# The last two heads of an attention on one Trainium2 core: TensorE's instructions in another order, the first sum over partitions one head earlier, Wo behind the last products

## The chip, the cores and the metric

The kernel runs on one core of a Trainium2 chip. The metric is the device time of one execution in microseconds (us). Before the change it was 390.81 us, the median of three runs (390.24 to 394.16).

The engines are written as the profile writes them: PE is TensorE (PEld its weight loads), DVE is VectorE, ACT is ScalarE, POOL is GpSimd, SP is SyncE, which issues the transfers.

## The reference

One layer in three parts, each with a layer norm ahead and a residual behind: a cross-attention of 128 tokens over 2048 context tokens, a Mamba2 block, and a mixture of eight experts. The change touches the end of the attention alone.

```python
def _L0_xattn_ref(query, key, value, Wq, Wk, Wv, Wo):   # query 1x128x512, key = value 1x2048x512
    NUM_HEADS, NUM_KV_HEADS, HEAD_DIM = 32, 8, 16
    rep = 4
    q = (query @ Wq).reshape(b, sq, 32, 16).transpose(0, 2, 1, 3)
    k = (key @ Wk).reshape(b, sk, 8, 16).transpose(0, 2, 1, 3)
    v = (value @ Wv).reshape(b, sk, 8, 16).transpose(0, 2, 1, 3)
    k = jnp.repeat(k, rep, axis=1)
    v = jnp.repeat(v, rep, axis=1)
    scores = jnp.einsum('bhqd,bhkd->bhqk', q, k) * 16 ** -0.5
    probs = jax.nn.softmax(scores, axis=-1)
    out = jnp.einsum('bhqk,bhkd->bhqd', probs, v)
    return out.transpose(0, 2, 1, 3).reshape(b, sq, 512) @ Wo

x = x + _L0_xattn_ref(_layernorm(x), ctx, ctx, Wq, Wk, Wv, Wo)
x = x + _L0_attn_ref(_layernorm(x), ...)     # Mamba2, eight groups
x = x + _L0_ffn_ref(_layernorm(x), ...)      # eight experts, top two
```

## The kernel before

Each engine has a program of its own, written out by hand, and runs it in order; semaphores are the only link between them. No scheduler or planner is involved: the order in the source is the order on the engine.

**One key head of the attention.** There are eight key heads (i = 0 to 7), each with four query heads of 128 tokens, so 512 query columns. The 2048 keys are 16 blocks of 128 (b = 0 to 15).

- `rows(i, s, c)`, L1019, eight per head: scores with the queries on the partitions, two 512-column products. DVE takes their maximum (L701). `maxima_to_rows`, L1029, then lays the eight-part maximum out as two rows in PSUM, and ACT's `take_maxima` (L496) copies them into the operand, so that the second computation of the scores has the maximum taken off.
- `columns(i, s, b)`, L1042, 16 per head: the scores of key block b with the keys on the partitions, one bf16 product of 98 rows and 512 columns. It writes one of three PSUM banks in turn, so for b over 2 it waits until the exponential of block b - 3 has read its bank (semaphore `probs`). The first, b = 0, waits for `take_maxima` (`m_copied`); b = 1 waits for the last exponential of the head before.
- ACT takes the exponential of each block (L514) into one of eight buffers, one instruction of 128x512 per block. Between blocks 3 and 4 it saves the finished products of the head before out of PSUM bank 6 (`save_pv`, L502).
- `product(i, s, grp)`, L1053, four per head: probabilities times values for the four blocks 4 grp to 4 grp + 3, four fp32 products of 32 stationary columns, each in a partition quarter of its own, accumulated in bank 6. Group 0 waits for the exponential of block 4, which stands behind `save_pv` on ACT; the others wait for their last block's.

Heads 0 to 5 run in a loop with `head_rest` and `head_start`, where the `rows` of the next heads stand between the `columns`. `head_rest(6)` follows outside the loop, then the last head by `quarter(i, s, grp)`: two columns, one product, two columns.

**The end of the attention.** Around the last head's quarters stand the steps that turn the saved products into the result:

- `combine(f, js)`, L1155, is the first sum over partitions: for f = 0 of heads 0 to 3 into bank 0, for f = 1 of heads 4 to 6 into bank 3. It needs those heads' `save_pv`, and its banks must be free of row scores. DVE copies each sum to SBUF (L731, L733).
- `by_token(f, n)`, L1164, four transpositions into bank 2; DVE divides by the softmax's denominator (`normalize`, L721 and L723).
- `by_feature(n, ks)`, L1178, transposes back; DVE copies to `xT` (`take_features`, L727).
- `last_by_token`, L1171, is sum and transposition in one for the last head, behind its `save_pv`.
- `project_attention(k)`, L1184, four fp32 products with Wo, accumulated in bank 1; k = 0 and 1 need the first `take_features`, k = 2 the second, k = 3 the third.

The last of these lets DVE add the residual (L747), and the second layer norm begins. PE meanwhile runs 13 products that nobody reads (`keep_warm`, L958) and then waits for the norm.

In the kernel before, the order of this end is: columns 0 and 1, product(6, 3), columns 2 and 3, combine(0), columns 4 and 5, product(7, 0), columns 6 and 7, combine(1), by_token(0), columns 8 and 9, product(7, 1), columns 10 and 11, by_feature(0), by_token(1), columns 12 and 13, project(0), columns 14 and 15, product(7, 2), by_feature(1), product(7, 3), project(1), last_by_token, project(2), by_feature(2), project(3).

Of the kernel before, what the change touches and what calls it, by code (L numbers as in the profile page):

```python
# [29 lines left out]
P = 128  # L30
# [5 lines left out]
KVH = 8  # L36
REP = 4
NKB = SK // P
KCOLS, QCOLS = SK, REP * P
SLOTS = 3  # L40
# [37 lines left out]
def build(nc, d):  # L78
    ctx = ExitStack()
    with ctx:  # L80
# [577 lines left out]
        def _(dve):  # L658
# [59 lines left out]
            def normalize(out, by_head, inverse, denominator, n):  # L718

                dve.wait_ge(otr, n + 1)  # L720
                dve.reciprocal(inverse, denominator).then_inc(onorm, 1)  # L721
                dve.wait_ge(onorm, 2 * n + 1)
                dve.tensor_tensor(out, by_head, inverse.to_broadcast(list(by_head.shape)), ALU.mult).then_inc(onorm, 1)  # L723

            def take_features(n, ks):
                dve.wait_ge(ot_psum, n + 1)
                dve.tensor_copy(xT[:, ks], ps[:, 0, P * ks.start:P * ks.stop].rearrange(  # L727
                    "p (k n) -> p k n", n=P)).then_inc(ot_copied, 1)

            dve.wait_ge(combined, 1)  # L730
            dve.tensor_copy(csb[:, 0], ps[:, 0, :]).then_inc(comb_copied, 1)  # L731
            dve.wait_ge(combined, 2)
            dve.tensor_copy(csb[0:96, 1], ps[0:96, 3, :]).then_inc(comb_copied, 1)  # L733
            tokens = ps[:, 2, :].rearrange("p (r j c) -> p r j c", r=REP, j=4)
            by_kv = [otok[:, 256 * f:256 * f + 256].rearrange("p (j r c) -> p r j c", j=4, r=REP) for f in range(2)]
            rden0 = rden[:, 0:16].rearrange("p (r j o) -> p r j o", r=REP, o=1)
            rden1 = rden[:, 16:28].rearrange("p (r j o) -> p r j o", r=REP, o=1)
            normalize(by_kv[0], tokens[:, :, :, 0:HD], rden0, tokens[:, :, :, HD:HD + 1], 0)
            take_features(0, slice(0, 2))
            normalize(by_kv[1][:, :, 0:3], tokens[:, :, 0:3, 0:HD], rden1, tokens[:, :, 0:3, HD:HD + 1], 1)  # L740
            take_features(1, slice(2, 3))
# [209 lines left out]
        def _(pe):  # L951
# [143 lines left out]
                if turns is not None:  # L1095
                    rows(i + 2, (s + 2) % SLOTS, 2)

            def quarter(i, s, grp, filler=None):

                columns(i, s, 4 * grp)  # L1100
                columns(i, s, 4 * grp + 1)
                if grp in (1, 2):
                    product(i, s, grp - 1)
                elif grp == 0:
                    product(i - 1, (s + 2) % SLOTS, 3)
                if filler is not None:
                    filler(0)
                columns(i, s, 4 * grp + 2)
                columns(i, s, 4 * grp + 3)
                if grp == 3:  # L1110
                    product(i, s, 2)

            pe.wait_ge(const_set, 7)
            n_v = 0
            for c in range(8):
# [26 lines left out]
            with pe.Fori(0, 2) as t:  # L1142
                for u in range(3):
# [1 line left out]
                                            - (KQ_LOADS - KQ_REST) * ((u + 2) % SLOTS == 0))  # L1145
                    head_rest(t * 3 + u, u, turns)
                    head_start(t * 3 + (u + 1), (u + 1) % SLOTS)
            head_rest(KVH - 2, (KVH - 2) % SLOTS)

            def combine(f, js):  # L1150

# [23 lines left out]
            def by_feature(n, ks):  # L1175
                pe.wait_ge(onorm, 2 * n + 2)
                for k in ks:
                    last = pe.transpose(ps[:, 0, P * k:P * k + P], otok[:, P * k:P * k + P], ident)  # L1178
                last.then_inc(ot_psum, 1)
# [6 lines left out]
                    last.then_inc(attn_psum, 1)  # L1186


            i, s = KVH - 1, (KVH - 1) % SLOTS
            pe.wait_ge(row_maxed, 8 * KVH)  # L1190
            quarter(i, s, 0)
            combine(0, (0, 1, 2, 3))
            quarter(i, s, 1)
            combine(1, (0, 1, 2))
            by_token(0, P)
            quarter(i, s, 2)
            by_feature(0, (0, 1))
            by_token(1, 96)
            pe.wait_ge(ld_woa, 16)
            quarter(i, s, 3, filler=project_attention)  # L1200
            by_feature(1, (2,))
            product(i, s, 3)
            project_attention(1)
            last_by_token()
            project_attention(2)
            by_feature(2, (3,))
            project_attention(3)


# [225 lines left out]
```

## Time and profile before

| | before |
|---|---|
| median of three runs | 390.81 us (390.24 to 394.16) |
| the profiled execution | 390.18 us, span 388.4 us |
| PE busy | 376.1 us, 97% of the span |
| PEld / DVE / ACT / POOL busy | 273.3 / 290.6 / 280.0 / 140.5 us |
| TensorE's granted clock | full speed (2.4 GHz) in all 40 slices |
| stretch from column 4 of the seventh head to the residual's addition | 117.94 to 145.06 us |

All times below are from the start of the span of this one execution. In the timeline a row is a group of neighbouring instructions of one kind: start, length up to the end of the last one, engine, line, operation, operands, count, and in brackets the idle time of the engine before it with what ended it. Matmuls overlap in the pipeline, so what one costs is read from start to start, not from its length. An fp32 product appears as two instructions.

### The profile page before, as it was taken

The numbers are of one execution on the slowest core, as the hardware profiler recorded it, in microseconds if no ns is written. First come the engines' busy times: TensorE is split into PE (matmuls) and PEld (weight loads), VectorE is DVE, ScalarE is ACT, GpSimd is POOL, SyncE is SP. The second block draws the span as 40 slices with busy tenths as digits, with TensorE's granted clock in tenths as the row PEclk, the third lists the DMA queues.
The fourth block names the chain that finished last, engine by engine and source line by source line (L and its number), as shares of the span: only waits on it lengthen the run. The fifth ranks groups of instructions, "written<-read, shape, count | busy, mean of one in ns | idle before, by whom it ended". The sixth has DMA issues, their size and how long they took to land.

```text
span 388.4 us, 7858 instructions
## 1 busy us (share of the span) xinstructions
PE 376.1 (97%) x2673; PEld 273.3 (70%) x2673; DVE 290.6 (75%) x586; ACT 280.0 (72%) x491; POOL 140.5 (36%) x108
## 2 busy tenths in 40 slices
PE   7899999999999999998999999999999999999996
PEld 2668622232332247998999899999989999876785
DVE  1648698888886225897785978868696886987995
ACT  1231468788778633568997989699897989989822
POOL 0700100000000000046795867669585776661000
PEclk9999999999999999999999999999999999999999
DMA  7912389984450000689799796979969696280000
GB/s 271 379 33 44 71 284 307 309 316 135 136 149 3 0 2 0 224 351 423 311 366 386 245 369 233 402 273 336 392 236 371 231 378 217 88 344 0 0 2 27
DMA packets 12100, 83.90 MB, mean 216 GB/s; under 512 B 2880, under 2 KB 4288, under 8 KB 6064
## 3 DMA queue, kind: packets, MB, share of 16 engines
q1 hardware_dynamic: 12080, 83.64, 58.6%
q8 instruction: 12, 0.20, 0.2%
q14 instruction: 8, 0.07, 0.0%
HBM read 79.37 MB, written 0.33 MB: 205 GB/s over the span
## 4 chain that ended last, share of the span: by engine, by line
PE 78%; DVE 9%; ACT 5%; DMA 4%; issue 2%; SPq 0%; POOL 0%; POOLq 0%; ACTq 0%; DVEq 0%
PE ps L1225 25%; PE ps L1253 10%; PE ps L1053 8%; PE ps L1042 7%; PE ps L1019 7%; PE ps L1348 6%; PE ps L1306 3%; PE ps L974 3%; PE ps L1007 3%; DVE arena_b L789 2%; DMA arena_a<-in_ctx 2%; DMA wo<-in_wout 2%; DVE we_low L850 2%; DVE arena_b L889 1%; PE ps L1290 1%
## 5 line engine op out<-in xcount | busy, mean ns | idle before, releaser
L701 DVE TENSOR_REDUCE small<-ps 128x1 f32<-128x1024 f32 x64 | 75.4, 1220 | 14.4 <-PE ps L1019 13.7
L437 POOL TENSOR_TENSOR wo_low<-wo,wo_high 128x1024 fp32r<-128x1024 f32 x30 | 71.0, 2389 | 29.4 <-DVE yw_low L835 15.5
L514 ACT ACTIVATE arena_a<-ps 128x512 f32<-128x512 f32 x128 | 67.3, 601 | 16.6 <-PE ps L1042 16.3
L1225 PE MATMUL ps<-xT,wg 128*128 128x128 f32 x576 | 67.1, 275 | 0.0
L1225 PEld LDWEIGHTS ps<-xT,wg 128*128 128x128 f32 x576 | 65.7, 192 | 0.0
L1225 PE MATMUL ps<-xT,wx 128*128 128x128 f32 x512 | 59.2, 276 | 0.0
L1225 PEld LDWEIGHTS ps<-xT,wx 128*128 128x128 f32 x512 | 57.8, 192 | 1.2 <-issue 1.2
L789 DVE SCALAR_TENSOR_TENSOR arena_b<-ps,cpar,arena_b 128x127 f32<-128x127 f32 (+2 forms) x168 | 44.3, 340 | 3.0 <-ACT arena_b L539 3.0
L563 ACT ACTIVATE wo_high<-wo 128x1024 fp32r<-128x1024 f32 x32 | 31.9, 1045 | 13.8 <-DMA wo<-in_wout 13.8
L431 POOL TENSOR_TENSOR arena_b<-arena_b,cscol 128x512 f32<-128x512 f32 x32 | 32.3, 1044 | 23.0 <-DVE cscol L800 22.6
L1042 PE MATMUL ps<-arena_b 98*128 98x512 bf16 x128 | 40.0, 382 | 0.5 <-ACT arena_a L514 0.5
L1019 PE MATMUL ps<-arena_b 96*128 96x512 bf16 x128 | 38.3, 380 | 0.5 <-DVE small L701 0.3
L1042 PEld LDWEIGHTS ps<-arena_b 98*128 98x128 bf16 x128 | 10.3, 96 | 36.4 <-ACT arena_a L514 29.1
L1053 PE MATMUL ps<-arena_a,arena_b 128*32 128x512 f32 x256 | 35.2, 604 | 0.5 <-ACT arena_a L514 0.5
L397 POOL COPY arena_b<-bc 128x256 f32<-128x256 f32 x8 | 3.1, 402 | 86.5 <-PE ps L1053 58.2
L889 DVE TENSOR_TENSOR arena_b<-arena_b 128x512 f32<-128x512 f32 x32 | 27.1, 904 | 7.8 <-ACT arena_b L588 7.8
L835 DVE SCALAR_TENSOR_TENSOR yw_low<-arena_b,cpar,yw_high 128x128 fp32r<-128x128 f32 x64 | 18.4, 347 | 9.5 <-ACT yw_high L571 9.5
L1019 PEld LDWEIGHTS ps<-arena_b 96*128 96x128 bf16 x128 | 11.6, 98 | 16.3 <-DVE small L701 7.8
L789 DVE SCALAR_TENSOR_TENSOR arena_b<-ps,par,arena_b 128x127 f32<-128x127 f32 (+2 forms) x72 | 19.0, 340 | 2.7 <-ACT arena_b L539 2.7
L539 ACT ACTIVATE arena_b<-ps,cpar 128x128 f32<-128x128 f32 x56 | 20.9, 456 | 0.0
L387 POOL TENSOR_TENSOR small<-small 128x1 f32<-128x1 f32 x3 | 1.7, 557 | 50.8 <-DVE small L665 50.8
L571 ACT ACTIVATE yw_high<-arena_b,cpar 128x128 fp32r<-128x128 f32 x64 | 19.5, 389 | 0.0
(160 smaller groups left out, 610.8 us busy)
## 6 DMA issues: line engine op xcount, KB each, us to landing
wx<-in_wx SPq DMA_DIRECT2D x8, 2048.0 KB, 7.7
wg<-in_wg SPq DMA_DIRECT2D x8, 2048.0 KB, 8.8
wo<-in_wout SPq DMA_DIRECT2D x8, 2048.0 KB, 8.0
we<-in_we SPq DMA_DIRECT2D x8, 1024.0 KB, 10.3
arena_b<-cs_rows SPq DMA_DIRECT2D x8, 1024.0 KB, 8.1
arena_a<-in_ctx SPq DMA_DIRECT2D x3, 1024.0 KB, 12.5
arena_b<-arena_b SPq DMA_DIRECT2D x42, 64.0 KB, 2.4
wg<-in_wbc SPq DMA_DIRECT2D x1, 2048.0 KB, 12.1
```

Source lines behind the costliest of these rows:

```text
L431: pool.tensor_tensor(dif[:, c], rows[:, c], cscol[:, bass.ds(g * GH + 4 * c, 4)].unsqueeze(2) .to_broadcast([P, 4, P]), ALU.subtract).then ...
L437: pool.tensor_tensor(wo_l[:, 2 * q:2 * q + 2], wo_v[:, 2 * q:2 * q + 2], wo_h[:, 2 * q:2 * q + 2], ALU.subtract).then_inc(wol_ready, 1)
L514: act.activation(pb[:, b % 8], ps[:, score_bank(s, b), :], ACT.Exp, scale=SCALE).then_inc(probs, 1)
L563: act.activation(wo_h[:, 2 * q:2 * q + 2], wo_v[:, 2 * q:2 * q + 2], ACT.Copy).then_inc(woh_ready, 1)
L701: dve.tensor_reduce(mx[:, c:c + 1], ps[:, 2 * (c % 2):2 * (c % 2) + 2, :], AX.XY, ALU.max).then_inc(row_maxed, 1)
L789: dve.scalar_tensor_tensor(xs[:, b, late:], ps[:, banks + h, P * j:P * j + P - late], cp[:, b, k:k + 1], xs[:, b, late:], ALU.mult, ALU.ad ...
L889: dve.tensor_tensor(em[:, c], em[:, c], cbm[:, bass.ds(g, 1)].to_broadcast([P, 4, P]), ALU.mult).then_inc(em_ready, 1)
L1019: last = pe.matmul(ps[:, 2 * (c % 2) + j, :], kq[0:KROWS, s, KCOLS + P * r:KCOLS + P * r + P], kq[0:KROWS, s, at:at + 512], start=True, st ...
L1042: pe.matmul(ps[:, score_bank(s, b), :], kq[0:KROWS + MROWS, s, P * b:P * b + P], kq[0:KROWS + MROWS, s, KCOLS:], start=True, stop=True).th ...
L1053: last = pe.matmul(ps[32 * j:32 * j + 32, 6, :], vw[:, s, 4 * grp + j], pb[:, (4 * grp + j) % 8], start=grp == 0, stop=grp == 3, tile_posi ...
L1225: last = pe.matmul(ps[:, banks + b // HB, P * (b % HB):P * (b % HB) + P], w[:, b, k], xT[:, k], start=k == 0, stop=k == KC - 1)
L1253: last = pe.matmul(ps[:, 6, :], (yw_l if n == 1 else yw_h)[:, b], (wo_l if n == 2 else wo_h)[:, b], start=n == 0 and b == 0, stop=n == 2 a ...
```

## The change

PE's order from `head_rest(6)` to the last product with Wo is written out anew, and `quarter` is gone. The instructions are the same ones. The seventh head's columns and the last head's rows change places once (column 10 stands behind the last `rows`). combine(0) moves from the last head into the seventh, ahead of its column 15, with a wait of its own for the maxima that free bank 0. by_token(0) moves from behind combine(1) to behind column 1 of the last head; columns stand in threes around the products; all four products with Wo stand behind product(7, 3). On DVE the copy of the second sum moves behind the first division. ACT's, POOL's and SP's orders are unchanged.

```diff
             dve.wait_ge(combined, 1)
             dve.tensor_copy(csb[:, 0], ps[:, 0, :]).then_inc(comb_copied, 1)
-            dve.wait_ge(combined, 2)
-            dve.tensor_copy(csb[0:96, 1], ps[0:96, 3, :]).then_inc(comb_copied, 1)
...
             normalize(by_kv[0], tokens[:, :, :, 0:HD], rden0, tokens[:, :, :, HD:HD + 1], 0)
+            dve.wait_ge(combined, 2)
+            dve.tensor_copy(csb[0:96, 1], ps[0:96, 3, :]).then_inc(comb_copied, 1)
             take_features(0, slice(0, 2))
...
-            head_rest(KVH - 2, (KVH - 2) % SLOTS)
...
+            i, s = KVH - 2, (KVH - 2) % SLOTS
+            last_i, last_s = KVH - 1, (KVH - 1) % SLOTS
...
+            columns(i, s, 12)
+            columns(i, s, 13)
+            columns(i, s, 14)
+            pe.wait_ge(row_maxed, 8 * last_i + 7)
+            combine(0, (0, 1, 2, 3))
+            columns(i, s, 15)
+            pe.wait_ge(probs, i * NKB + 14)
+            maxima_to_rows(last_i, s)
+            product(i, s, 2)
+
             pe.wait_ge(row_maxed, 8 * KVH)
-            quarter(i, s, 0)
-            combine(0, (0, 1, 2, 3))
-            quarter(i, s, 1)
+            columns(last_i, last_s, 0)
+            columns(last_i, last_s, 1)
+            by_token(0, P)
+            columns(last_i, last_s, 2)
+            columns(last_i, last_s, 3)
+            product(i, s, 3)
+            for b in (4, 5, 6):
+                columns(last_i, last_s, b)
+            product(last_i, last_s, 0)
+            columns(last_i, last_s, 7)
+            columns(last_i, last_s, 8)
             combine(1, (0, 1, 2))
-            by_token(0, P)
-            quarter(i, s, 2)
+            for b in (9, 10, 11):
+                columns(last_i, last_s, b)
+            product(last_i, last_s, 1)
+            columns(last_i, last_s, 12)
+            columns(last_i, last_s, 13)
             by_feature(0, (0, 1))
+            columns(last_i, last_s, 14)
             by_token(1, 96)
+            columns(last_i, last_s, 15)
+            product(last_i, last_s, 2)
+            product(last_i, last_s, 3)
+            by_feature(1, (2,))
             pe.wait_ge(ld_woa, 16)
-            quarter(i, s, 3, filler=project_attention)
-            by_feature(1, (2,))
-            product(i, s, 3)
+            project_attention(0)
+            last_by_token()
             project_attention(1)
-            last_by_token()
+            by_feature(2, (3,))
             project_attention(2)
-            by_feature(2, (3,))
             project_attention(3)
```

**The seventh head's end, on PE.** Before, from column 12 of the seventh head to column 0 of the last (L1042 columns, L1029 the maxima, L1053 a product):

```order
L1042 MATMUL ps<-arena_b 128x512 [waits probs] x4
L1029 MATMUL ps<-identb,small 2x128 [waits m_step,probs]
L1029 MATMUL ps<-identb,small 2x128 x3
L1053 MATMUL ps<-arena_a,arena_b 32x512 [waits probs]
L1053 MATMUL ps<-arena_a,arena_b 32x512 x3
L1042 MATMUL ps<-arena_b 128x512 [waits probs,m_copied,row_maxed]
```

Column 15 followed column 14 directly. In the changed kernel the same place reads (L1139 is `combine`):

```order
L1042 MATMUL ps<-arena_b 128x512 [waits probs] x3
L1139 MATMUL ps<-arena_a,cst 32x512 [waits pv_saved,row_maxed]
L1139 MATMUL ps<-arena_a,cst 32x512 x3
L1042 MATMUL ps<-arena_b 128x512 [waits probs]
L1029 MATMUL ps<-identb,small 2x128 [waits m_step,probs]
L1029 MATMUL ps<-identb,small 2x128 x3
L1053 MATMUL ps<-arena_a,arena_b 32x512 [waits probs]
L1053 MATMUL ps<-arena_a,arena_b 32x512 x3
L1042 MATMUL ps<-arena_b 128x512 [waits probs,m_copied,row_maxed]
```

The first sum now stands between columns 14 and 15, and the maxima and all behind them one sum later.

**Around the last head's first product, on PE.** Before, from product(6, 3) to product(7, 0) (L1155 is `combine`):

```order
L1053 MATMUL ps<-arena_a,arena_b 32x512 [waits probs]
L1053 MATMUL ps<-arena_a,arena_b 32x512 x3
L1042 MATMUL ps<-arena_b 128x512
L1042 MATMUL ps<-arena_b 128x512 [waits probs]
L1155 MATMUL ps<-arena_a,cst 32x512 [waits pv_saved]
L1155 MATMUL ps<-arena_a,cst 32x512 x3
L1042 MATMUL ps<-arena_b 128x512 [waits probs] x2
L1053 MATMUL ps<-arena_a,arena_b 32x512 [waits vslot_ready,probs]
```

Columns 2 to 5 and the first sum stood between the two products. In the changed kernel, from by_token(0) (L1148) to product(7, 0):

```order
L1148 MATMUL ps<-cst,arena_b 128x128 [waits comb_copied]
L1148 MATMUL ps<-cst,arena_b 128x128 x3
L1042 MATMUL ps<-arena_b 128x512
L1042 MATMUL ps<-arena_b 128x512 [waits probs]
L1053 MATMUL ps<-arena_a,arena_b 32x512 [waits probs]
L1053 MATMUL ps<-arena_a,arena_b 32x512 x3
L1042 MATMUL ps<-arena_b 128x512 [waits probs] x3
L1053 MATMUL ps<-arena_a,arena_b 32x512 [waits vslot_ready,probs]
```

by_token(0) and columns 2 and 3 now stand ahead of product(6, 3), and only columns 4 to 6 between it and product(7, 0).

**The end, on PE.** Before, from columns 14 and 15 of the last head (L1178 `by_feature`, L1184 `project_attention`, L1171 `last_by_token`):

```order
L1042 MATMUL ps<-arena_b 128x512 [waits probs] x2
L1053 MATMUL ps<-arena_a,arena_b 32x512 [waits probs]
L1053 MATMUL ps<-arena_a,arena_b 32x512 x3
L1178 MATMUL ps<-cst,arena_b 128x128 [waits onorm]
L1053 MATMUL ps<-arena_a,arena_b 32x512 [waits probs]
L1053 MATMUL ps<-arena_a,arena_b 32x512 x3
L1184 MATMUL ps<-arena_a,xT 128x512
L1171 MATMUL ps<-cst,arena_a 128x32 [waits pv_saved]
L1171 MATMUL ps<-cst,arena_a 128x32 x3
L1184 MATMUL ps<-arena_a,xT 128x512 [waits ot_copied]
L1178 MATMUL ps<-cst,arena_b 128x128 [waits onorm]
L1184 MATMUL ps<-arena_a,xT 128x512 [waits ot_copied]
```

The last transposition stood directly ahead of the product that needs its copy. In the changed kernel, from column 15 (L1162 `by_feature`, L1168 `project_attention`, L1155 `last_by_token`):

```order
L1042 MATMUL ps<-arena_b 128x512 [waits probs]
L1053 MATMUL ps<-arena_a,arena_b 32x512 [waits probs]
L1053 MATMUL ps<-arena_a,arena_b 32x512 x3
L1053 MATMUL ps<-arena_a,arena_b 32x512 [waits probs]
L1053 MATMUL ps<-arena_a,arena_b 32x512 x3
L1162 MATMUL ps<-cst,arena_b 128x128 [waits onorm]
L1168 MATMUL ps<-arena_a,xT 128x512 [waits ot_copied,ld_woa]
L1155 MATMUL ps<-cst,arena_a 128x32 [waits pv_saved]
L1155 MATMUL ps<-cst,arena_a 128x32 x3
L1168 MATMUL ps<-arena_a,xT 128x512
L1162 MATMUL ps<-cst,arena_b 128x128 [waits onorm]
L1168 MATMUL ps<-arena_a,xT 128x512 [waits ot_copied] x2
```

The last two products of the head now stand side by side, all four products with Wo behind them, and one product with Wo between the last transposition and the product that needs its copy.

## Rows read from the trace of the kernel before

**Rows 1.** The page, 40 slices: TensorE's granted clock and what the transfers moved

```profile
PEclk9999999999999999999999999999999999999999
GB/s 271 379 33 44 71 284 307 309 316 135 136 149 3 0 2 0 224 351 423 311 366 386 245 369 233 402 273 336 392 236 371 231 378 217 88 344 0 0 2 27
```

**Rows 2.** Chain of waits, the piece behind the attention's end: start us, us, what

```profile
145.06 0.70 DVE res L747
```

**Rows 3.** Timeline of PE, last two heads: start us, us, instructions, idle before

```profile
123.61 0.82 PE L1042 MATMUL ps<-arena_b 98*128 98x512 bf16 x3
124.77 0.39 PE L1042 MATMUL ps<-arena_b 98*128 98x512 bf16 x1 [0.34 <-ACT arena_a L514]
125.25 0.22 PE L1029 MATMUL ps<-identb,small 128*2 128x128 bf16 x1
...
126.43 0.39 PE L1042 MATMUL ps<-arena_b 98*128 98x512 bf16 x1
126.98 0.39 PE L1042 MATMUL ps<-arena_b 98*128 98x512 bf16 x1 [0.17 <-ACT arena_a L514]
127.30 1.06 PE L1053 MATMUL ps<-arena_a,arena_b 128*32 128x512 f32 x8
...
128.84 1.06 PE L1155 MATMUL ps<-arena_a,cst 128*32 128x512 f32 x8
...
130.91 1.06 PE L1053 MATMUL ps<-arena_a,arena_b 128*32 128x512 f32 x8 [0.47 <-ACT arena_a L514]
...
133.43 0.66 PE L1164 MATMUL ps<-cst,arena_b 128*128 128x128 f32 x4
133.93 0.60 PE L1042 MATMUL ps<-arena_b 98*128 98x512 bf16 x2
...
135.89 0.39 PE L1178 MATMUL ps<-cst,arena_b 128*128 128x128 f32 x2
...
136.45 0.60 PE L1042 MATMUL ps<-arena_b 98*128 98x512 bf16 x2
136.88 1.04 PE L1184 MATMUL ps<-arena_a,xT 128*128 128x512 f32 x2
137.76 0.60 PE L1042 MATMUL ps<-arena_b 98*128 98x512 bf16 x2
```

**Rows 4.** Timeline of PE, the end, from the last transposition ahead of product(7, 3)

```profile
139.28 0.33 PE L1178 MATMUL ps<-cst,arena_b 128*128 128x128 f32 x1
139.54 1.07 PE L1053 MATMUL ps<-arena_a,arena_b 128*32 128x512 f32 x8
140.53 1.13 PE L1184 MATMUL ps<-arena_a,xT 128*128 128x512 f32 x2
141.50 0.97 PE L1171 MATMUL ps<-cst,arena_a 128*128 128x32 f32 x8
142.31 1.10 PE L1184 MATMUL ps<-arena_a,xT 128*128 128x512 f32 x2
143.25 0.27 PE L1178 MATMUL ps<-cst,arena_b 128*128 128x128 f32 x1
143.90 1.13 PE L1184 MATMUL ps<-arena_a,xT 128*128 128x512 f32 x2 [0.38 <-DVE xT L727]
```

**Rows 5.** Timeline of DVE: the step behind all eight maxima of the last head

```profile
124.02 0.16 DVE L704 TENSOR_REDUCE small<-small 128x4 f32<-128x8 f32 x1
```

**Rows 6.** Timeline of ACT, same stretch: L496 takes maxima, L502 saves products, L514 exponentials

```profile
125.71 0.59 ACT L496 ACTIVATE arena_b<-ps 2x512 bf16<-2x512 f32 x1
126.33 1.68 ACT L514 ACTIVATE arena_a<-ps 128x512 f32<-128x512 f32 x3
...
129.70 0.60 ACT L502 ACTIVATE arena_a<-ps 128x512 f32<-128x512 f32 x1
...
138.17 1.08 ACT L514 ACTIVATE arena_a<-ps 128x512 f32<-128x512 f32 x2 [0.23 <-PE ps L1042]
140.67 0.60 ACT L502 ACTIVATE arena_a<-ps 128x512 f32<-128x512 f32 x1 [1.41 <-PE ps L1053]
```

More of the change, by code:

```diff
@@ L1096, in head_rest @@
                     rows(i + 2, (s + 2) % SLOTS, 2)
[L1098 to L1111, printed above, removed]
             pe.wait_ge(const_set, 7)
@@ L1186, in project_attention @@
                     last.then_inc(attn_psum, 1)
-            i, s = KVH - 1, (KVH - 1) % SLOTS
-            pe.wait_ge(row_maxed, 8 * KVH)
-            quarter(i, s, 0)
-            combine(0, (0, 1, 2, 3))
-            quarter(i, s, 1)
-            combine(1, (0, 1, 2))
-            by_token(0, P)
-            quarter(i, s, 2)
+            i, s = KVH - 2, (KVH - 2) % SLOTS
+            last_i, last_s = KVH - 1, (KVH - 1) % SLOTS
+            columns(i, s, 4)
+            columns(i, s, 5)
+            rows(last_i, last_s, 4)
@@ new lines, in _ @@
+            columns(i, s, 6)
+            rows(last_i, last_s, 5)
+            product(i, s, 0)
+            columns(i, s, 7)
+            columns(i, s, 8)
+            rows(last_i, last_s, 6)
+            columns(i, s, 9)
+            rows(last_i, last_s, 7)
+            columns(i, s, 10)
+            columns(i, s, 11)
+            product(i, s, 1)
+            columns(i, s, 12)
[3 more added lines that the diff above has]
+            combine(0, (0, 1, 2, 3))
```

## The prediction

> **What bounds the kernel now.** I read four views, from the whole to the place. First the page: PE is busy nearly all the time, at the full clock of 2.4 GHz in every slice, and around the end of the attention almost nothing is transferred: slices 13 to 16 (each 9.7 us, so 116 to 155 us) move 3, 0, 2 and 0 GB/s [rows 1]. So neither a slower clock nor a transfer lies at this place, and what comes behind it (the residual, the norm, the projections, whose weights have landed) hangs on the residual's addition at 145.06 [rows 2]. If that moves, the rest should move with it, one for one.
>
> Then the chain of waits: from the seventh head to there it runs over PE, and leaves it in a few places only. The timeline of PE shows these as idle time in brackets with the releaser [rows 3, 4], and ACT's shows what PE waited for [rows 6]. The reader is to see five places:
>
> - column 15 of the seventh head. Three columns go at 0.22 each (0.82 for three, 0.39 for a single one: (0.82 - 0.39) / 2 = 0.22), so it could start at 123.61 + 3 x 0.22 = 124.27; it starts at 124.77, behind an exponential: 0.50.
> - the maxima behind it: 124.99 by slots, 125.25 in fact: 0.26, also behind ACT.
> - column 1 of the last head: 126.65 by slots, 126.98 in fact: 0.33. It needs the seventh head's last exponential, which stands behind `take_maxima` on ACT.
> - product(7, 0): 0.47 by its bracket, for the exponential that stands behind `save_pv`.
> - project(3): 143.51 by slots (143.25 + 0.26), 143.90 in fact: 0.39, behind DVE's copy of the last transposition.
>
> That is 1.95 us of waiting in a stretch in which PE otherwise works. ACT is not the bound there; it waits for columns.
>
> **The change, part by part.** No instruction is added or taken away, so the time can only come out of these waits, or go into new ones. I lay the new order out with prices from start to start [rows 3, 4]: a column 0.22, and 0.32 ahead of a product (126.98 to 127.30); a product 0.99 (139.54 to 140.53); a first sum the same, since it has the same shape and length (1.06, at 128.84); by_token(0) 0.50 (133.43 to 133.93); by_feature(0) and by_token(1) together 0.56 (135.89 to 136.45); one transposition 0.26 (139.28 to 139.54).
>
> Up to column 12 of the seventh head (123.61) a column and a pair of rows only change places, on a PE that does not wait there: nothing, and at most one column's 0.22 if the earlier pair must wait for its maximum.
>
> *Seventh head's end.* Columns 12 to 14 take 0.76, combine(0) starts at 124.37. Its new wait is for the seventh maximum; the step behind all eight begins at 124.02 [rows 5], so it costs nothing. Column 15 follows at 125.36: its wait of 0.50 is filled, and the sum is 0.49 longer than that. The maxima begin at 125.58, behind the exponential they waited for until 125.25. Maxima and product(6, 2) took 1.18 (125.25 to 126.43), so column 0 of the last head comes at 126.76, which is 0.33 later than now. Queued behind this on ACT is `take_maxima`, 0.46 behind the maxima's start (125.25 to 125.71): 126.04; the seventh head's last exponential 0.62 behind that, at 126.66, ends at 127.26, and column 1 follows 0.05 later at 127.31 [rows 3, 6]. The wait of 0.33 stays as it is.
>
> *Up to product(7, 0).* by_token(0) from 127.53 to 128.03 (DVE's copy of the first sum has the 2 us from the sum's end, 124.37 + 1.06, to there), columns 2 and 3 to 128.57, product(6, 3) to 129.56, columns 4 to 6 to 130.32. `save_pv` starts 1.13 behind its product's start (139.54 to 140.67, ACT idle), so at 129.70, and product(7, 0) starts 1.21 behind `save_pv` (129.70 to 130.91) [rows 3, 6]: 130.91. The wait is now 0.59 instead of 0.47, and both orders start product(7, 0) at the same time. But the new one then has by_token(0) and column 6 behind it: 0.50 + 0.22 = 0.72 ahead.
>
> *Up to product(7, 3).* product(7, 0) to 131.90, columns 7 and 8 to 132.44, combine(1) to 133.43, three columns to 134.19, product(7, 1) to 135.18, columns 12 and 13 to 135.62, the transpositions and column 14 (0.56 + 0.22) to 136.40, column 15 to 136.72, product(7, 2) to 137.71. ACT's exponential of block 12 starts 0.41 behind its column (137.76 to 138.17): 135.59; three more at 0.48 (1.08 for two, 0.60 for one) put the last at 137.03, its end at 137.63, 0.03 inside PE's own time with the 0.05 for the signal. So product(7, 3) starts at 137.71 and PE and ACT come out level; whatever ACT is late beyond that counts in full.
>
> The row gives 0.48 us from exponential to exponential [rows 6]. The Trainium skill, "ScalarE: Activation LUTs", section on what a table load costs, has 186 ns + 0.833 ns per element for an instruction with immediate scale and bias, less about 93 ns where they follow each other; estimated from that page, 0.52 us for 512. By it the last exponential would end 0.12 later and product(7, 3) start about 0.09 later, and the gain below would be 0.99; I go by the row.
>
> *The end.* From 138.70, behind product(7, 3): by_feature(1) 0.26, project(0) 0.97 (140.53 to 141.50), last_by_token 0.81, project(1) 0.94 (142.31 to 143.25), by_feature(2) 0.26, project(2) 0.88 (136.88 to 137.76), project(3) 1.13 to its end: 5.25, against 4.50 now (140.53 to 143.90 + 1.13 = 145.03). The end is 0.75 longer because project(0) and by_feature(1) now stand in it, and it has no wait: last_by_token needs `save_pv`, at 137.71 + 1.13 + 0.60 = 139.44, and comes at 139.93; project(3) comes 1.14 behind the last transposition where DVE needed 0.65 (143.25 to 143.90) [rows 4]. DVE's division of the first heads has some 8 us between by_token(0) and by_feature(0), where 2.46 was enough (133.43 to 135.89), so its copy of the second sum may stand behind it for nothing.
>
> PE ends at 138.70 + 5.25 = **143.95 instead of 145.03: 1.08 us less**. Checked by the waits: 1.95 before, 0.33 + 0.59 after, so 1.03. The profiled execution's own time is 390.18, which gives 389.10. The median of three runs is 0.63 above that execution (390.81); a median of the changed kernel may lie as much above, so I predict midway, 390.5 - 1.1 = **389.4 us**.
>
> Not shown by any row are a transposition directly behind a single column and a column behind one, and a product behind a product. The first is bounded by 0 and by the 0.10 that a column pays ahead of a product, at two new places: 0 to 0.2. The second by 0.10 less (no change of shape in between) and by 0.07 more (a full 1.06). I take 0 for both, as by_feature(0) behind columns shows no extra. With the 0.22 of rows and columns the likeliest case reaches from 0.6 to 1.4 gained.
>
> **The rivals.**
>
> *ACT stays the bound of the last head, and the longer end is paid: slower.* If the last exponential ended where it does now (138.17 + 1.08 = 139.25), product(7, 3) would start at 139.30, and PE end at 139.30 + 0.99 + 5.25 = 145.54, 0.51 later: 390.7, and 391.0 if the 0.33 by which the last head starts later came on top. It decides from an end of 138.74 on; the layout has 137.63. For it: the last head starts later, and the layout has only 0.03 to spare. Against it: ACT's own wait ahead of its last two exponentials ends with a column [rows 6], so it is fed late rather than slow.
>
> *The change does nothing.* The lead at product(7, 0) is lost again if the last exponential comes 0.72 later than laid out: then only the wait at project(3) is saved (0.39, so 389.8), and with the 0.2 for transpositions between columns and the 0.22 for rows and columns nothing is left: 390.2, or up to 390.8 on the median's scale. For it: product(7, 0) starts no earlier than now. Against it: the five waits are real, and two of them are filled with work that exists anyway.
>
> *More than laid out.* If `save_pv` and the exponential behind it came without the wait of 0.59, and columns three ahead filled column 1's wait as well, PE would have no wait left: 1.95 gained, 388.2 to 388.8. Against it: both hang on ACT's order, which is unchanged.
>
> **How the numbers follow.** As laid out 0.72; nothing 0.14; slower by the ACT bound 0.07; more than laid out 0.07. The predicted time is that of the first; its own range with the run-to-run offset is 388.7 to 390.2. For 8 in 10 I add half of the nothing case and some of the larger gain: 388.4 to 390.7. A measurement of this kernel tells about 1% from no change, 3.9 us. All waits of the stretch together are 1.95, and the slower case costs under 1, so every case lies within 1%: same 0.95; faster 0.02 and slower 0.03 are left for a scatter like that of the run at 394.16.
>
> **What would show it.** In the changed kernel's timeline: product(7, 0) at 130.8 to 131.0 with a wait for ACT of 0.5 to 0.6; column 15 of the seventh head and the maxima without one; product(7, 3) at 137.6 to 137.9; no idle time in brackets ahead of the last product with Wo; the residual's addition near 144.0, and everything behind it earlier by the same. The prediction is wrong if product(7, 3) starts after 138.8 (ACT bound), if a new wait stands at a transposition (DVE late), or if the stretch behind 145 us gives the time back.

## The result and the profile after

The changed kernel takes 389.69 us, the median of 12 runs (388.48 to 391.28); the kernel before, in 12 runs beside them, 391.43 us (390.24 to 394.16). The ratio is 0.9953, with a 95% interval of 0.9935 to 0.9970. That is 1.84 us less (391.43 x 0.0047), with 1.2 to 2.5 by the interval: well under 1%, but not nothing. Forecast were 389.4 us and a gain of 1.1 us. The time lies in the range given, the gain does not lie where the sum put it: 1.08 is below the interval, and the 0.6 to 1.4 of the likeliest case end below the 1.84. That the time came so close is in part luck: the sum was taken from 390.5, midway between the one profiled execution (390.18) and the median of three runs (390.81), where the twelve runs gave 391.43. A baseline 0.9 too low and a gain 0.7 too small nearly cancel.

The page of the changed kernel, its span, PE's busy time and the granted clock:

```profile
span 386.6 us, 7859 instructions
PE 376.4 (97%) x2673; PEld 273.6 (71%) x2673; DVE 291.0 (75%) x586; ACT 279.9 (72%) x491; POOL 140.3 (36%) x108
PEclk9999999999999999999999999999999999999999
```

The span is 1.8 us shorter, at the same full clock. To see where it went I measure one stretch in every kernel: from column 12 of the seventh head (the first of three columns, 123.61 in [rows 3]) to the residual's addition (145.06, [rows 2]). Before, it is 145.06 - 123.61 = 21.45 us. The same stretch of the changed kernel on PE (start us, us, instructions, idle before; L1139 is `combine`, L1148 `by_token`, L1155 `last_by_token`, L1162 `by_feature`, L1168 `project_attention`):

```profile
123.41 0.82 PE L1042 MATMUL ps<-arena_b 98*128 98x512 bf16 x3
124.16 1.07 PE L1139 MATMUL ps<-arena_a,cst 128*32 128x512 f32 x8
125.16 0.39 PE L1042 MATMUL ps<-arena_b 98*128 98x512 bf16 x1
125.47 0.22 PE L1029 MATMUL ps<-identb,small 128*2 128x128 bf16 x1
...
126.65 0.90 PE L1042 MATMUL ps<-arena_b 98*128 98x512 bf16 x2
127.39 0.60 PE L1148 MATMUL ps<-cst,arena_b 128*128 128x128 f32 x4
...
130.62 1.06 PE L1053 MATMUL ps<-arena_a,arena_b 128*32 128x512 f32 x8 [0.45 <-ACT arena_a L514]
...
136.42 2.09 PE L1053 MATMUL ps<-arena_a,arena_b 128*32 128x512 f32 x16
138.44 0.33 PE L1162 MATMUL ps<-cst,arena_b 128*128 128x128 f32 x1
138.61 1.02 PE L1168 MATMUL ps<-arena_a,xT 128*128 128x512 f32 x2
139.47 0.97 PE L1155 MATMUL ps<-cst,arena_a 128*128 128x32 f32 x8
140.28 1.10 PE L1168 MATMUL ps<-arena_a,xT 128*128 128x512 f32 x2
141.22 0.27 PE L1162 MATMUL ps<-cst,arena_b 128*128 128x128 f32 x1
141.33 1.88 PE L1168 MATMUL ps<-arena_a,xT 128*128 128x512 f32 x4
```

Column 15 of the seventh head has no idle time in brackets any more, and neither has the last product with Wo: it runs on directly from the one before (four instructions in one row at 141.33). The maxima had no bracket before either; they now begin 0.31 behind column 15 (125.16 to 125.47) instead of 0.48. The wait ahead of product(7, 0) is the one of [rows 3], 0.45 now against 0.47. The chain of waits ends the attention at

```profile
143.25 0.70 DVE res L747
```

so the stretch is 143.25 - 123.41 = **19.84 us, 1.61 less**. The remaining 0.2 of the span has nothing to do with the change. It lies in the first transfer of the chain, before and then changed:

```profile
2.60 8.70 DMA arena_a<-in_ctx
2.60 8.50 DMA arena_a<-in_ctx
```

From column 4 of the seventh head to column 12, where one column and a pair of rows changed places, it is 5.67 before (117.94 to 123.61) and 5.68 after (117.73 to 123.41): that costs nothing.

Behind the residual's addition the changed kernel takes 386.6 - 143.25 = 243.3, the one before 388.4 - 145.06 = 243.3: in this pair the gain is carried to the end one for one, as the first part of the prediction had it. One pair alone does not show that, since this piece scatters from execution to execution: it is 243.2 to 245.0 in the kernels below, and 388.6 - 143.90 = 244.7 in a second execution of the changed kernel. The medians bear it out: 1.84 less, 1.2 to 2.5 by the interval, with 1.61 inside.

ACT in the same stretch:

```profile
126.51 2.82 ACT L514 ACTIVATE arena_a<-ps 128x512 f32<-128x512 f32 x5
129.49 0.60 ACT L502 ACTIVATE arena_a<-ps 128x512 f32<-128x512 f32 x1 [0.16 <-PE ps L1053]
129.98 1.57 ACT L514 ACTIVATE arena_a<-ps 128x512 f32<-128x512 f32 x3
132.05 1.08 ACT L514 ACTIVATE arena_a<-ps 128x512 f32<-128x512 f32 x2 [0.50 <-PE ps L1042]
133.58 1.57 ACT L514 ACTIVATE arena_a<-ps 128x512 f32<-128x512 f32 x3 [0.44 <-PE ps L1042]
135.33 2.06 ACT L514 ACTIVATE arena_a<-ps 128x512 f32<-128x512 f32 x4 [0.17 <-PE ps L1042]
138.58 0.60 ACT L502 ACTIVATE arena_a<-ps 128x512 f32<-128x512 f32 x1 [1.19 <-PE ps L1053]
```

The exponentials now come in groups of three and four. The last ends at 135.33 + 2.06 = 137.39, 13.98 behind column 12; before it ended at 138.17 + 1.08 = 139.25 [rows 6], 15.64 behind it. PE still waits for it a little, which no bracket of PE shows, as product(7, 2) and product(7, 3) stand in one row of 16. The weight loads of product(7, 3) show it (PEld; the bracket is idle time of the weight loads, not of PE):

```profile
137.44 0.16 PEld L1053 LDWEIGHTS ps<-arena_a,arena_b 128*32 128x32 f32 x8 [0.86 <-ACT arena_a L514]
```

product(7, 3) starts at 137.44, 0.05 behind the end of the exponential and 1.02 behind product(7, 2) (136.42). DVE's copy of the second sum, which the change moved behind the first division, is not on this way: it ends at 133.96 and by_token(1), which needs it, starts at 135.78.

### The profile page after: what moved, and what is told of

Same layout as the page of the kernel before. It is cut to its first block, busy times and chain, and to the rows that moved or that the text cites. A ratio compares the mean times of both kernels' runs of the same rounds, so it can differ in the third digit from the quotient of the medians.

```text
span 386.6 us, 7859 instructions
## 1 busy us (share of the span) xinstructions
PE 376.4 (97%) x2673; PEld 273.6 (71%) x2673; DVE 291.0 (75%) x586; ACT 279.9 (72%) x491; POOL 140.3 (36%) x108
## 4 chain that ended last, share of the span: by engine, by line
PE 80%; DVE 8%; DMA 4%; ACT 4%; issue 2%; SPq 0%; POOL 0%; POOLq 0%; ACTq 0%; DVEq 0%
PE ps L1248 25%; PE ps L1276 10%; PE ps L1053 8%; PE ps L1042 8%; PE ps L1019 7%; PE ps L1371 6%; PE ps L1007 4%; PE ps L1329 3%; PE ps L974 3%; DVE arena_b L789 2%; DMA arena_a<-in_ctx 2%; DMA wo<-in_wout 2%; DVE we_low L850 2%; DVE arena_b L889 1%; PE ps L1313 1%
## 5 line engine op out<-in xcount | busy, mean ns | idle before, releaser
L514 ACT ACTIVATE arena_a<-ps 128x512 f32<-128x512 f32 x128 | 67.3, 603 | 14.4 <-PE ps L1042 14.0
L1042 PE MATMUL ps<-arena_b 98*128 98x512 bf16 x128 | 40.0, 382 | 0.2
L1042 PEld LDWEIGHTS ps<-arena_b 98*128 98x128 bf16 x128 | 10.3, 96 | 35.8 <-ACT arena_a L514 29.3
L1053 PE MATMUL ps<-arena_a,arena_b 128*32 128x512 f32 x256 | 35.2, 604 | 0.5 <-ACT arena_a L514 0.5
```

Source lines behind the costliest of these rows:

```text
L514: act.activation(pb[:, b % 8], ps[:, score_bank(s, b), :], ACT.Exp, scale=SCALE).then_inc(probs, 1)
L1042: pe.matmul(ps[:, score_bank(s, b), :], kq[0:KROWS + MROWS, s, P * b:P * b + P], kq[0:KROWS + MROWS, s, KCOLS:], start=True, stop=True).th ...
L1053: last = pe.matmul(ps[32 * j:32 * j + 32, 6, :], vw[:, s, 4 * grp + j], pb[:, (4 * grp + j) % 8], start=grp == 0, stop=grp == 3, tile_posi ...
```

## The experiments

All are read by the stretch, which the profile of one execution gives to a few hundredths; single times scatter by more than the effects. What it measured in each:

| kernel | column 12 | residual | stretch |
|---|---|---|---|
| before | 123.61 | 145.06 | 21.45 |
| changed | 123.41 | 143.25 | 19.84 |
| changed, a second time | 124.06 | 143.90 | 19.84 |
| changed, transposition between the last products | 124.92 | 144.93 | 20.01 |
| changed, end with Wo as before | 123.69 | 144.41 | 20.72 |
| changed, first sum in the last head again | 124.12 | 144.05 | 19.93 |
| changed, columns in pairs | 123.92 | 144.53 | 20.61 |
| before, end with Wo as in the change | 123.95 | 145.13 | 21.18 |
| changed, by_token(0) between columns 0 and 1 | 124.14 | 143.70 | 19.56 |
| the same, seventh head's sums saved by DVE | 123.89 | 143.28 | 19.39 |
| the same kernel, second execution | 123.11 | 142.51 | 19.40 |
| changed, by_token(0) in two halves | 124.53 | 144.07 | 19.54 |

**Does the stretch repeat?**

> The changed kernel once more, unaltered: how well the stretch from column 12 of the seventh head to the residual's addition repeats. If it is set by the order alone, 19.84 again to within 0.03, wherever column 12 itself comes (it came between 123.4 and 124.9 in kernels that are the same up to there); if the transfers of the first 40 us reach into it, it scatters by tenths. The time against the kernel before should again be 1.2 to 2.5 us lower.

It does: 143.90 - 124.06 = 19.84, with column 12 itself 0.65 later than the first time: the order sets the stretch, and what scatters lies outside it. Timed again, the changed kernel took 389.53 us (12 runs) against 390.86 before, ratio 0.9956 (0.9935 to 0.9976).

**What the end is made of.** The sum had priced the end behind product(7, 3) at 5.25 us. The rows above give 141.33 + 1.88 - 138.44 = 4.77, from the start of the transposition to the end of the last product with Wo. Theory: a step's price depends on its neighbours, because a change between products of 32 stationary columns and full ones costs PE time. Rival: the prices hold and the gain came from elsewhere.

```diff
             product(last_i, last_s, 2)
+            by_feature(1, (2,))
             product(last_i, last_s, 3)
-            by_feature(1, (2,))
```

> Measured is the stretch from column 12 of the seventh head to the residual's addition: 21.45 us before, 19.84 after. Here by_feature(1) stands between product(7, 2) and product(7, 3) again, all else as in the change. Theory 'row prices': steps cost what the rows of before gave them, so the transposition fills the short wait for the last exponential (0.1) and the end loses its 0.26: 19.8. Theory 'neighbours': what changes PE's array between products of 32 stationary columns and full products costs about 0.1 each time; here two such changes come back in the middle, and project(0) directly behind product(7, 3) costs 0.96 where it costs 0.86 behind a transposition: 20.0.

PE at the end of this kernel:

```profile
137.94 1.06 PE L1053 MATMUL ps<-arena_a,arena_b 128*32 128x512 f32 x8
138.93 0.33 PE L1162 MATMUL ps<-cst,arena_b 128*128 128x128 f32 x1
139.19 1.06 PE L1053 MATMUL ps<-arena_a,arena_b 128*32 128x512 f32 x8
140.19 1.12 PE L1168 MATMUL ps<-arena_a,xT 128*128 128x512 f32 x2
141.15 0.97 PE L1155 MATMUL ps<-cst,arena_a 128*128 128x32 f32 x8
```

The transposition now costs 0.26 again (138.93 to 139.19), as in [rows 4], where ahead of a product with Wo it cost 0.17 (138.44 to 138.61). project(0) directly behind product(7, 3) costs 0.96 (140.19 to 141.15), where it cost 0.86 (138.61 to 139.47). The 0.26 is no wait for the last exponential, which ends at 138.91 here, ahead of the transposition. The stretch is 20.01: the theory of the neighbours has it, the rival's 19.8 falls. The Trainium skill, "TensorEngine Tiling (Array Packing)", section "Key Properties", states that a change of the tiling mode, not merely of the tile, drains TensorE. The trace agrees in that each of the two changes here costs about 0.1 us; that it is a drain, no row shows.

**What each part of the change is worth.** First the end:

```diff
             product(last_i, last_s, 1)
+            by_feature(0, (0, 1))
+            by_token(1, 96)
+            pe.wait_ge(ld_woa, 16)
             columns(last_i, last_s, 12)
             columns(last_i, last_s, 13)
-            by_feature(0, (0, 1))
+            project_attention(0)
             columns(last_i, last_s, 14)
-            by_token(1, 96)
             columns(last_i, last_s, 15)
             product(last_i, last_s, 2)
+            by_feature(1, (2,))
             product(last_i, last_s, 3)
-            by_feature(1, (2,))
-            pe.wait_ge(ld_woa, 16)
-            project_attention(0)
+            project_attention(1)
             last_by_token()
-            project_attention(1)
+            project_attention(2)
             by_feature(2, (3,))
-            project_attention(2)
             project_attention(3)
```

> The changed kernel with the end of before: project(0) between columns 13 and 14, by_feature(1) between the last two products, project(1), last_by_token, project(2), by_feature(2), project(3); by_feature(0) and by_token(1) ahead of column 12. Stretch 21.45 before, 19.84 after. Theory 'row prices': only the wait ahead of project(3) comes back (0.39): 20.2. Theory 'neighbours': the wait and the changes of the array's shape come back: 20.6, with the last product at 1.13 and the last but one transposition's product at 0.25 again.

```profile
142.59 0.27 PE L1162 MATMUL ps<-cst,arena_b 128*128 128x128 f32 x1
143.25 1.13 PE L1168 MATMUL ps<-arena_a,xT 128*128 128x512 f32 x2 [0.38 <-DVE xT L727]
```

The wait for DVE's copy is back at 0.38 by its bracket, and the last product takes 1.13 again. The stretch is 20.72, 0.1 more than the theory of the neighbours had, so the end is worth 0.88 in the new order. The bracket does not tell all that the wait costs: from the start of the last transposition to the last product it is 0.66 here (142.59 to 143.25) and 0.11 in the changed kernel (141.22 to 141.33), so filling this wait is worth 0.55 of the 0.88.

Then the first sum:

```diff
-            pe.wait_ge(row_maxed, 8 * last_i + 7)
-            combine(0, (0, 1, 2, 3))
...
-            by_token(0, P)
...
             for b in (4, 5, 6):
                 columns(last_i, last_s, b)
+            combine(0, (0, 1, 2, 3))
             product(last_i, last_s, 0)
...
             combine(1, (0, 1, 2))
+            by_token(0, P)
```

> The changed kernel with the first sum back in the last head, behind columns 4 to 6 and ahead of product(7, 0), and by_token(0) behind combine(1). Stretch 21.45 before, 19.84 after. Theory 'lead': the sum in the seventh head fills the waits at column 15 and at the maxima and is the source of the 0.72 that the forecast had at product(7, 0); without it 20.4 to 20.6. Rival 'any filler': in its old place the sum fills the wait ahead of product(7, 0) instead (0.5), and the last head starts 0.3 earlier; then the place of the sum is worth nothing: 19.9.

```profile
125.28 0.39 PE L1042 MATMUL ps<-arena_b 98*128 98x512 bf16 x1 [0.34 <-ACT arena_a L514]
...
127.50 0.92 PE L1042 MATMUL ps<-arena_b 98*128 98x512 bf16 x3 [0.16 <-ACT arena_a L514]
128.34 1.06 PE L1053 MATMUL ps<-arena_a,arena_b 128*32 128x512 f32 x8
129.34 0.82 PE L1042 MATMUL ps<-arena_b 98*128 98x512 bf16 x3
130.09 1.06 PE L1139 MATMUL ps<-arena_a,cst 128*32 128x512 f32 x8
130.97 1.04 PE L1053 MATMUL ps<-arena_a,arena_b 128*32 128x512 f32 x8
```

The waits at column 15 and at column 1 are those of [rows 3] again, but the wait ahead of product(7, 0) is gone: the sum fills it. The product starts 130.97 - 124.12 = 6.85 behind column 12 instead of 7.21. The stretch is 19.93, only 0.09 more than with the sum in the seventh head. The same work fills one wait or the other; the theory that the move into the seventh head is the source of the gain falls. This is not the sum's place of before, though: there it stood ahead of columns 4 and 5, and the wait of 0.47 ahead of product(7, 0) was left. What that old place costs in the new order no run shows.

Then the grouping of the columns:

```diff
-            for b in (4, 5, 6):
-                columns(last_i, last_s, b)
+            columns(last_i, last_s, 4)
+            columns(last_i, last_s, 5)
             product(last_i, last_s, 0)
+            columns(last_i, last_s, 6)
             columns(last_i, last_s, 7)
+            combine(1, (0, 1, 2))
             columns(last_i, last_s, 8)
-            combine(1, (0, 1, 2))
-            for b in (9, 10, 11):
-                columns(last_i, last_s, b)
+            columns(last_i, last_s, 9)
             product(last_i, last_s, 1)
+            columns(last_i, last_s, 10)
+            columns(last_i, last_s, 11)
+            by_feature(0, (0, 1))
             columns(last_i, last_s, 12)
             columns(last_i, last_s, 13)
-            by_feature(0, (0, 1))
+            by_token(1, 96)
             columns(last_i, last_s, 14)
-            by_token(1, 96)
             columns(last_i, last_s, 15)
```

> The changed kernel with columns in pairs from column 4 of the last head on: 4, 5, product(7, 0), 6, 7, combine(1), 8, 9, product(7, 1), 10, 11, by_feature(0), 12, 13, by_token(1), 14, 15, product(7, 2). Stretch 21.45 before, 19.84 after. Theory 'threes': columns three ahead keep ACT fed; with pairs ACT waits as before, its last exponential ends about 0.7 later and product(7, 3) waits for it: 20.5. Rival: PE's own work sets the end and the grouping is worth nothing: 19.9.

```profile
131.14 1.06 PE L1053 MATMUL ps<-arena_a,arena_b 128*32 128x512 f32 x8 [0.67 <-ACT arena_a L514]
...
137.58 2.21 PE L1053 MATMUL ps<-arena_a,arena_b 128*32 128x512 f32 x16
```

```profile
132.57 1.09 ACT L514 ACTIVATE arena_a<-ps 128x512 f32<-128x512 f32 x2 [0.99 <-PE ps L1042]
...
135.63 3.04 ACT L514 ACTIVATE arena_a<-ps 128x512 f32<-128x512 f32 x6 [0.45 <-PE ps L1042]
```

ACT waits 0.99 for a column again, where it waits 0.50 with threes, and works off the last six exponentials in one piece up to 135.63 + 3.04 = 138.67, 14.75 behind column 12 against 13.98. product(7, 3), in the row of 16, waits for that; the stretch is 20.61, so columns in threes are worth 0.77, which is just what the last exponential comes later by (14.75 - 13.98).

Last the end alone, on the kernel before:

```diff
-            quarter(i, s, 3, filler=project_attention)
-            by_feature(1, (2,))
+            quarter(i, s, 3)
             product(i, s, 3)
+            by_feature(1, (2,))
+            project_attention(0)
+            last_by_token()
             project_attention(1)
-            last_by_token()
-            project_attention(2)
             by_feature(2, (3,))
+            project_attention(2)
             project_attention(3)
```

> The kernel before with the end of the change alone: project(0) to project(3), the transpositions between them and last_by_token behind product(7, 3), nothing else moved. Stretch from column 12 of the seventh head to the residual's addition: 21.45 before, 19.84 after. Taking the end back from the changed kernel cost 0.88. Theory 'level': that is worth so much only where ACT's last exponential is early enough; in the old order columns stand in pairs, so product(7, 3) will wait for the exponential with project(0) gone from in front of it, and most of the gain is lost in that wait: 20.9 to 21.1. Rival 'additive': the end is worth its 0.88 by itself: 20.6.

```profile
136.22 3.05 ACT L514 ACTIVATE arena_a<-ps 128x512 f32<-128x512 f32 x6 [0.45 <-PE ps L1042]
```

The stretch is 21.18, a gain of 0.27 where the same end is worth 0.88 in the new order; it came out a little above what was expected. With project(0) gone from between the columns, ACT's last six exponentials run without a break to 136.22 + 3.05 = 139.27, which is 15.32 behind column 12, and product(7, 3) waits for them. The two parts need each other: threes bring the exponentials forward, and only then is there something to gain behind the last product. That is why 0.88, 0.77 and 0.09 do not add up to 1.61.

**What is left in it.** Ahead of product(7, 3) two more waits remain in the changed kernel: column 1 of the last head (126.65 + 0.22 = 126.87 by slots, 126.65 + 0.90 - 0.39 = 127.16 in fact, so 0.29) and product(7, 0). The first by a change of two lines:

```diff
             columns(last_i, last_s, 0)
+            by_token(0, P)
             columns(last_i, last_s, 1)
-            by_token(0, P)
```

> The changed kernel with by_token(0) between columns 0 and 1 of the last head, where PE waits 0.29 for the seventh head's last exponential. Stretch 19.84 after. If the wait is filled and all behind it moves up, product(6, 3) and with it the save of its sums and product(7, 0) come 0.2 to 0.3 earlier: 19.55 to 19.65. Rival: ACT gets column 1 later by 0.15, and the wait ahead of product(7, 0) or product(7, 3) grows by as much: 19.8.

```profile
127.39 0.39 PE L1042 MATMUL ps<-arena_b 98*128 98x512 bf16 x1
127.61 0.60 PE L1148 MATMUL ps<-cst,arena_b 128*128 128x128 f32 x4
128.05 0.81 PE L1042 MATMUL ps<-arena_b 98*128 98x512 bf16 x3
...
131.08 1.06 PE L1053 MATMUL ps<-arena_a,arena_b 128*32 128x512 f32 x8 [0.46 <-ACT arena_a L514]
```

The three columns follow without a gap, product(7, 0) keeps its 0.46, and the stretch is 19.56: the wait at column 1 is gone and nothing took its place. Then, on top of this, ACT's save of the seventh head goes to DVE:

```diff
+            dve.wait_ge(pv_groups, 4 * (KVH - 1))
+            dve.tensor_copy(pvs[:, KVH - 2], ps[:, 6, :]).then_inc(pv_saved, 1)
...
-                    if b == 4 and not first:
+                    if b == 4 and not first and not last:
                         save_pv(i - 1)
...
+            pe.wait_ge(pv_saved, KVH - 1)
             product(last_i, last_s, 0)
```

> The run before this one, and DVE instead of ACT saves the seventh head's sums (behind the first division; product(7, 0) waits for that save itself). ACT then goes from block 3's exponential to block 4's without 0.49 us for the save. Stretch 19.84 after. If ACT's order is what makes product(7, 0) wait, its wait falls from 0.52 to 0.3: 19.35. Rival: the save on DVE (0.69 for a copy of this size, where ACT takes 0.60) ends later than the exponential and sets the wait itself: 19.6.

```profile
130.66 1.06 PE L1055 MATMUL ps<-arena_a,arena_b 128*32 128x512 f32 x8 [0.30 <-DVE arena_a L738]
```

The wait falls to 0.30, and its releaser is now DVE's copy: both the theory and its rival had a part of the truth, and the stretch is 19.39. The other way was to split by_token(0) in the changed kernel, so that it fills both waits (its third argument now says which of its transpositions it does):

```diff
             columns(last_i, last_s, 0)
+            by_token(0, P, (0, 1))
             columns(last_i, last_s, 1)
...
-            by_token(0, P)
...
             columns(last_i, last_s, 5)
+            by_token(0, P, (2, 3))
             columns(last_i, last_s, 6)
```

> The changed kernel with by_token(0)'s four transpositions in two pairs: two between columns 0 and 1 of the last head, two between columns 5 and 6, and product(6, 3) thereby ahead of column 4 by 0.44 more. Both remaining waits, 0.29 at column 1 and 0.52 at product(7, 0), get something to fill them. Stretch 19.84 after; if both are filled 19.3 to 19.5, and the time against the kernel before falls by about 2.0 to 2.1 us, a ratio of 0.9945. Rival: columns 2 and 3 reach ACT earlier, but the save behind product(6, 3) stays where it is, and nothing is gained: 19.8.

It measured 19.54, just outside what was expected, with 0.23 left ahead of product(7, 0), and 389.36 us in 11 runs against 391.41, ratio 0.9951 (0.9924 to 0.9977): by time not to be told from the change. The version with DVE's save, timed:

> The version in which by_token(0) stands between columns 0 and 1 and DVE saves the seventh head's sums, now timed. Its stretch was 19.4 against 19.84 of the change and 21.45 before, so it should take 2.0 us less than the kernel before (ratio near 0.995) and 0.4 less than the change; the latter is below what the rounds can tell. Rival: the stretch's gain is lost behind it, and it is no faster than the change.

It took 388.75 us (9 runs) against 390.86, ratio 0.9949 (0.9922 to 0.9977), with the stretch at 142.51 - 123.11 = 19.40 again. It is faster than the kernel before; that it is faster than the changed kernel, by the 0.44 us of the stretch, the timed runs cannot show.

## Why the prediction was right or wrong

- **What bounds the kernel, and that the gain carries through**: right, as far as the runs can tell. PE's waits shrank, and the piece behind the residual stayed at 243.3 in the pair profiled; it scatters up to 245.0 by itself, and the medians agree with the stretch.
- **Seventh head's end**: right in its mechanism. combine(0) 0.75 behind column 12 (forecast 0.76), column 15 1.75 (1.75), column 0 of the last head 126.65 - 123.41 = 3.24 (3.15), without a wait for the maximum that frees bank 0. The 0.09 is the column ahead of the maxima, taken at 0.22: it takes 0.31 where nothing is waited for, so 0.09 of the 0.26 read as a wait there was none.
- **Up to product(7, 0)**: right in size, 7.21 behind column 12 (forecast 7.30, as before the change). The term of 1.21 from `save_pv` to the product measured 1.13 (129.49 to 130.62): in the row it came from, the exponential began 0.56 behind the save (129.70 to 130.26), here 0.49 (129.49 to 129.98). The wait was forecast at 0.59, from slots, and set against a bracket of 0.47. By slots it is 0.51 now (130.62 - 129.35 - 0.76), by its bracket 0.45, a little under the 0.5 to 0.6 named as the sign.
- **Up to product(7, 3)**: right in time, with the two engines nearly level. The last exponential ends 13.98 behind column 12, forecast 137.63 - 123.61 = 14.02, and the product starts 137.44 - 123.41 = 14.03 behind it, forecast 14.10. But it was to start with PE, and it starts with ACT, 0.05 behind the exponential. The spacing of the exponentials is (2.06 - 0.60) / 3 = 0.49, so the row held. The Trainium skill's "ScalarE: Activation LUTs", section "What ACT_TABLE_LOAD costs", with the 0.52 estimated from it, would have put the end later.
- **The end**: here the sum failed. The term "5.25, against 4.50 now" measured 4.77. Step by step, forecast and measured: by_feature(1) 0.26 and 0.17, project(0) 0.97 and 0.86, last_by_token 0.81 and 0.81, project(1) 0.94 and 0.94, by_feature(2) 0.26 and 0.11, the last two products 2.01 and 1.88. The prices came from rows in which the step stood next to a product of 32 columns [rows 4: 139.28, 140.53] or behind a wait [rows 4: 143.90]. In the new order each stands next to full ones and behind no wait; only by_feature(1) still has a product of 32 columns on one side. That is 0.48 of the 0.53 by which the stretch came out shorter than forecast (21.45 - 1.08 = 20.37, measured 19.84).
- **What the gain was credited to**: half wrong. The lead of 0.72 at product(7, 0) was put down to by_token(0) and column 6 being done early. The place of the first sum in the seventh head makes 0.09 over a place directly ahead of product(7, 0). The columns in threes, which the sum held only for the way in which PE and ACT come out level, make 0.77, and the end 0.88 where the saved wait was counted at 0.39 (0.55 from start to start).
- **A product behind a product and the other unknown prices**: taken at 0, and in the total they are: the transposition behind product(7, 3) starts 138.44 - 123.41 = 15.03 behind column 12, where 138.70 - 123.61 = 15.09 was laid out. That hides two things that cancel. A step of this shape ahead of its like takes 0.88, not 0.99, where nothing is waited for (the first sum ahead of product(7, 0), 130.09 to 130.97, with the sum in the last head). Estimated from this, PE is ready for product(7, 3) at 136.42 + 0.88 = 137.30 and waits 0.14 for the exponential.
- **The rivals**: the slower one did not occur (it needed the last exponential 15.13 behind column 12), nor the one that does nothing. Of the one that gains more, its mechanism did not occur either: both waits it would have removed are still there (0.29 and 0.45), and the extra gain came from the prices of the end.

## What to carry to other kernels

Take the price of a step from a row in which its neighbours are those that it will have: next to products on part of the array, or right behind a wait, an fp32 step here cost about 0.1 us more. Before a moved step is credited with the wait that it fills, ask which nearer wait it could fill: here a place in the last head was worth as much within 0.09. And where two engines feed each other, lengthen the lead first and shorten the end second; the second alone gave 0.27 of its 0.88.

## What the runs showed of the hardware

A change of PE between products of 32 stationary columns and full ones cost about 0.1 us: a transposition 0.26 ahead of such a product and 0.17 ahead of a full one, a product with Wo 0.96 behind such a product and 0.86 behind a transposition. A transposition between two full products cost 0.11 (141.22 to 141.33). The shape is not all of it: project(1) takes 0.94 (140.28 to 141.22) between two steps on the full array, where project(0) takes 0.86, and no run here separates what makes that 0.08. And the stretch repeated to 0.01 us (19.84 twice; 19.39 and 19.40), while column 12, ahead of which the kernels are the same on PE but for one column and a pair of rows, came anywhere from 123.11 to 124.92 us. Changes of a few tenths are seen in the stretch and not in the time.
